# Requantising FFN activations on VectorE, with an f16 second layer and a layer-norm scaling on ScalarE

## Chip, cores, metric

The kernel runs on one core of a Trainium2 chip. The metric is device time in microseconds of one execution of the whole program, lower is better. The engines are TensorE (PE), VectorE (DVE), ScalarE (ACT), GpSimd (POOL) and SyncE (SP, which issues all DMAs).

## What is computed

One layer of a metaformer on x of shape 2 x 384 x 384 x 96:

```
x = x + conv(ln_c(x))           # sparse attention in 16x16 windows
t = x as tokens of 96 channels
t = t + ffn(ln_t(t))
```

The conv part takes each window of 256 tokens, picks 64 tokens for each of 6 heads by a router (top-k of sigmoid logits), runs attention among them, weighs by the router value, projects and scatters back. The FFN part emulates low-precision floats: `q_mul` rounds to 5 exponent and 2 mantissa bits (fp8e5), `q_acc` to 5 and 10 (f16):

```
def _qlinear(x, W, b):
    y = q_acc(einsum('bsk,nk->bsn', q_mul(x), q_mul(W)))
    return q_acc(y + q_mul(b))
h = relu(_qlinear(x, W1, b1))     # 96 -> 384
y = _qlinear(h, W2, b2)           # 384 -> 96
```

## The kernel before

The work is cut into 576 units of two windows (512 tokens, four tiles of 128 tokens). Eight units form a group for the top-k part, whose ranks travel through DRAM. The engines run one software pipeline: `schedule` calls a function `slot(z, on, ...)` on every engine for z = -1 to 602, and the letters in `on` say which stages the slot has. In slot z, with LEAD = 24: P is the first layer norm of unit z+1, Q its router logits, A and N gather and multiply for unit u = z-24, B is the attention of unit b = z-25, D the second layer norm of d = z-26, C the first FFN layer of c = z-27, E the second FFN layer and the output of e = z-28. The keyword arguments (s, q, i, r, a, f, p) are the per-group steps, in slots 8g to 8g+4; a slot without them is called plain here. The group loop is unrolled over eight slots, and its back edge lies between slots 8g+7 and 8g+8.

Nothing is planned at run time: each engine executes its slot in the written order and waits on semaphores, so the order on an engine is what the code below says. All tiles around the change are single buffers.

The second layer norm and the FFN go like this, by the names in the profile (some tiles share a prefix in it: `xn2` is shown as `xn` with fp8e5 output, `xc2` as `xc`, L426):

- DVE adds the attention result to `xr` (L678), takes statistics (`st2` L692, `mv2` L706), and writes `var` (L712, L715). ScalarE makes `est` from `var`, POOL refines it to `rstd` (L412 to L442).
- POOL: `z` (L408) and `xr` (L417) finish unit e; `xc2` (L426) and `xc` (L437) subtract the means of the second and first norm; `xn2` (L448) scales `xc2` into fp8; `xn` (L455), `hi` (L456) and `lo` (L460, both into `nx`) are the first norm of the next unit. `lo` waits for `hi`. This is POOL's order in a slot.
- TensorE transposes `xn2` (L829) in the next slot; ScalarE evacuates it as `xq`; TensorE multiplies by `w1q` (L810); ScalarE evacuates `h16`; DVE adds the bias and applies relu, `hb` (L657), three pieces of 512 per slot, by `biased(k)`.
- ScalarE casts each piece of `hb` into `hq` (fp8e5) by `squeezed(k)`, the last of them as the last instruction of its slot. TensorE reads all of `hq` in the second layer (L837) of the next slot, ahead of the transposes of `pr` (L848).
- ScalarE evacuates `y16`, POOL adds the bias (`z`) and the residual.

DVE's order at the end of a slot is: `att_l`, `hb` 0, `top` (L632), `hb` 1, two `sel` (L644), `vals` (L637), `hb` 2, in slots 8g+2 also `mask` (L615). The next slot begins with `mx` (L663), `val` and `sc` (L667), on which ScalarE's exponential `pr` waits; then `xr`, statistics, `selt` (L721), `rcp` (L727), `gain` (L729) and so on. `rcp` waits for TensorE's L857, which needs `prt`, the evacuated transpose of `pr`.

Of the kernel before, what the change touches and what calls it, by code (L numbers as in the profile page):

```python
# [5 lines left out]
BATCH, SIDE, C = 2, 384, 96  # L6
# [14 lines left out]
LEAD = 3 * GU  # L21
# [2 lines left out]
XRING = 40  # L24
NRING = 32
PRING = 4


def metaformer_layer(nc, x, wq_t, wk_t, wv, wo_t, projw_t, projb, wr, w1_t, b1, w2_t, b2,
                     ident_d, iota_d, slot_no_d, half_d, valcol_d, out):  # L30
    f32, f16, f8 = mybir.dt.float32, mybir.dt.float16, mybir.dt.float8e5
    ALU = mybir.AluOpType
    ACT = mybir.ActivationFunctionType
    AX = mybir.AxisListType
# [9 lines left out]
    with ExitStack() as ctx:  # L44
        def sb(name, shape, dt=f32):
            return ctx.enter_context(nc.sbuf_tensor(name, shape, dt))
# [19 lines left out]
        w1f = sb("w1f", [C, HID])  # L66
        w1q = sb("w1q", [C, HID], f8)
        w2f = sb("w2f", [128, 3, C])
        w2q = sb("w2q", [128, 3, C], f8)
        b1f = sb("b1f", [128, 3])  # L70
        b1q8 = sb("b1q8", [128, 3], f8)
        b1q = sb("b1q", [128, 3])
# [20 lines left out]
        rstd = sb("rstd", [128, 2, 4])  # L93
# [42 lines left out]
        xq = sb("xq", [C, 512], f8)  # L136
        h16 = sb("h16", [128, 3, 512], f16)
        hb = sb("hb", [128, 3, 512], f16)
        hq = sb("hq", [128, 3, 512], f8)
        y16 = sb("y16", [128, 4, C], f16)  # L140
        z16 = sb("z16", [128, 4, C], f16)

# [43 lines left out]
        def prior(eng, semaphore, count):  # L186

            if not isinstance(count, int) or count > 0:
                eng.wait_ge(semaphore, count)

        def apart(eng):

            eng.sem_inc(passed, 1)
# [157 lines left out]
        def _(pool):  # L351
# [39 lines left out]
            def slot(z, on, s=None, q=None, i=None, r=None, f=None, a=None, p=None):  # L391
                if s is not None:
                    pool.wait_ge(ex_done, s + 1)
                    apart(pool)
                    nc.gpsimd.tensor_scalar(ex[:], ex[:], 1.0, None, ALU.add).then_inc(exp1_done, 1)
                if i is not None:
                    order_sigmoids(i)
                if f is not None:
                    send_ranks(f)
                if a is not None:  # L400
                    attach_sigmoids(a)

                e, d, n = z - LEAD - 4, z - LEAD - 2, z + 1
                norm = "P" in on or "D" in on
                if "E" in on:
                    pool.wait_ge(y2_evac, e + 1)
                    prior(pool, out_done, e)
                    nc.gpsimd.tensor_tensor(z16[:], y16[:], b2q[:].unsqueeze(1).broadcast_to([128, 4, C]), ALU.add)\  # L408
                        .then_inc(z_done, 1)
                if norm:  # L410
                    pool.wait_ge(est_done, z + 2)
                    nc.gpsimd.tensor_tensor(sq[:], est[:], est[:], ALU.mult).then_inc(sq_done, 1)  # L412
                if "E" in on:
                    pool.wait_ge(z_done, e + 1)
                    apart(pool)
                    res = at(xr, e, XRING).rearrange("p o n -> p (o n)")
                    nc.gpsimd.tensor_tensor(res, res, z16[:].rearrange("p t c -> p (t c)"), ALU.add)\  # L417
                        .then_inc(out_done, 1)
                if norm:
                    pool.wait_ge(sq_done, z + 2)  # L420
                    nc.gpsimd.tensor_tensor(err[:], sq[:], var[:], ALU.mult).then_inc(err_done, 1)
                if "D" in on:
                    pool.wait_ge(mv2_done, d + 1)
                    prior(pool, xn2_done, d)
                    apart(pool)
                    nc.gpsimd.tensor_tensor(xc2[:], at(xr, d, XRING).rearrange("p o (t c) -> p (o t) c", t=4),  # L426
                                            mv2[:, :, 0:1].broadcast_to([128, 4, C]), ALU.subtract)\
                        .then_inc(xc2_done, 1)
                if norm:
                    pool.wait_ge(err_done, z + 2)  # L430
                    apart(pool)
                    nc.gpsimd.tensor_scalar(fix[:], err[:], -0.5, 1.5, ALU.mult, ALU.add).then_inc(fix_done, 1)
                if "P" in on:
                    pool.wait_ge(mv1_done, n + 1)
                    prior(pool, nh_done, n)
                    apart(pool)
                    nc.gpsimd.tensor_tensor(xc[:], at(xr, n, XRING).rearrange("p o (t c) -> p (o t) c", t=4),  # L437
                                            mv1[:, :, 0:1].broadcast_to([128, 4, C]), ALU.subtract)\
                        .then_inc(xc_done, 1)
                if norm:  # L440
                    pool.wait_ge(fix_done, z + 2)
                    nc.gpsimd.tensor_tensor(rstd[:], fix[:], est[:], ALU.mult).then_inc(rstd_done, 1)  # L442
                    pool.wait_ge(rstd_done, z + 2)
                if "D" in on:
                    pool.wait_ge(xc2_done, d + 1)
                    prior(pool, xt2_done, d)
                    apart(pool)
                    nc.gpsimd.tensor_tensor(xn2[:], xc2[:], rstd[:, 1].unsqueeze(2).broadcast_to([128, 4, C]),  # L448
                                            ALU.mult, saturate=False).then_inc(xn2_done, 1)
                if "P" in on:  # L450
                    pool.wait_ge(xc_done, n + 1)
                    prior(pool, xnt_done, n)
                    scale = rstd[:, 0].unsqueeze(2).broadcast_to([128, 4, C])
                    hi, lo = (at(nx, n, NRING)[:, :, k].rearrange("p o t c -> p (o t) c")[:, :, 0:C] for k in range(2))
                    nc.gpsimd.tensor_tensor(xn[:], xc[:], scale, ALU.mult).then_inc(xn_done, 1)  # L455
                    nc.gpsimd.tensor_tensor(hi, xc[:], scale, ALU.mult).then_inc(nh_done, 1)  # L456
                    pool.wait_ge(nh_done, n + 1)
                    pool.wait_ge(xn_done, n + 1)
                    apart(pool)
                    nc.gpsimd.tensor_tensor(lo, xn[:], hi, ALU.subtract).then_inc(split_done, 1)  # L460
# [4 lines left out]
        def _(act):  # L465
# [9 lines left out]
            nc.scalar.activation(wop[0:C, :], bank[2][0:C, 0:C], ACT.Copy).then_inc(weights, 1)  # L475

            def slot(z, on, s=None, q=None, i=None, r=None, f=None, a=None, p=None):
                u, b, c, e = z - LEAD, z - LEAD - 1, z - LEAD - 3, z - LEAD - 4

                def gathered(k):  # L480
                    act.wait_ge(xg_done[k], u + 1)
# [8 lines left out]
                def hidden(k):  # L490
                    act.wait_ge(h_done[k], c + 1)
                    prior(act, hb_done[k], c)
                    evac(h16[:, k, :], bank[6 + k % 2][:], h_evac[k])

                def squeezed(k):
                    act.wait_ge(hb_done[k], c + 1)
                    prior(act, y2_done, c)
                    apart(act)
                    evac(hq[:, k], hb[:, k], hq_ready)

                if s is not None:
                    act.wait_ge(lg_evac, (s + 1) * GU)
# [47 lines left out]
                if "B" in on:  # L550
                    act.wait_ge(at_done, b + 1)
                    evac(ats[0:C, :], bank[4][0:C, :], at_evac)
                if "C" in on:
                    squeezed(0)
                if "Q" in on:
                    act.wait_ge(lgt_done, z + 1)
                    prior(act, lg_done, z)
# [12 lines left out]
                if i is not None:  # L570
# [1 line left out]
                    prior(act, mask_done, i)  # L572
                    evac(vals[:].rearrange("r (n e) -> r e n", e=2),
                         bank[3][0:ROWS, 0:TOK].rearrange("r (e n) -> r e n", e=2), vals_ready)
                if "C" in on:
                    squeezed(1)
                if "Q" in on:
                    act.wait_ge(lg_done, z + 1)
                    if "R" in on or s is not None or q is not None or i is not None:
                        act.wait_ge(ex_done, (z - GU) // GU + 1)  # L580
                    dst = logit[:, bass.ds(z % GU * 2, 2)].rearrange("p w e h -> p (w e) h")
                    evac(dst, bank[5][:, 128:256].rearrange("p (t m) -> p t m", t=4)[:, :, 0:HEADS], lg_evac)
                if "C" in on:
                    squeezed(2)

            schedule(act, slot)

# [1 line left out]
        def _(dve):  # L589
# [1 line left out]
            dve.wait_ge(const_in, 16 * 16)  # L591
            V.tensor_copy(ident8[:], ident[:], saturate=False)
            V.tensor_copy(w1q[:], w1f[:], saturate=False)
            V.tensor_copy(w2q[:], w2f[:], saturate=False)
            V.tensor_copy(b1q8[:], b1f[:], saturate=False)
            V.tensor_copy(b2q8[:], b2f[:], saturate=False).then_inc(cast, 1)
            dve.wait_ge(cast, 1)
            dve.wait_ge(seed, 2)
            V.tensor_copy(b1q[:], b1q8[:])
            V.tensor_copy(b2q[:], b2q8[:]).then_inc(weights, 1)  # L600
            dve.wait_ge(weights, 4)
            dve.wait_ge(zeroed, 7)
# [48 lines left out]
            def slot(z, on, s=None, q=None, i=None, r=None, f=None, a=None, p=None):  # L651
                u, b, d, c = (z - LEAD - k for k in range(4))

                def biased(k):
                    prior(dve, hq_ready, 3 * c)
                    dve.wait_ge(h_evac[k], c + 1)
                    V.tensor_scalar(hb[:, k, :], h16[:, k, :], b1q[:, k:k + 1], 0.0, ALU.add, ALU.max)\  # L657
                        .then_inc(hb_done[k], 1)
# [95 lines left out]
                    replace(z - GU - 3)  # L754
                if "C" in on:
                    biased(2)
                if r is not None:
                    find_kept(r)

# [3 lines left out]
        def _(pe):  # L763
# [49 lines left out]
            def slot(z, on, s=None, q=None, i=None, r=None, f=None, a=None, p=None):  # L813
# [16 lines left out]
                                        start=True, stop=True)  # L830
                    last.then_inc(xt2_done, 1)
                if "E" in on:
                    pe.wait_ge(hq_ready, 3 * e + 3)
                    apart(pe)
                    for t in range(4):
                        for k in range(3):
                            last = T.matmul(bank[7][:, t * C:(t + 1) * C], hq[:, k, t * 128:(t + 1) * 128],  # L837
                                            w2q[:, k, :], start=k == 0, stop=k == 2)
                    last.then_inc(y2_done, 1)
# [130 lines left out]
```

## Time and profile before

| | us |
|---|---|
| median of 3 runs | 7027.28 (7017.33 to 7029.62) |
| profiled execution, its span | 7011.3 |
| median of the runs less this span | 16.0 |
| POOL `xn2` L448, 576 times | 533.5 |
| ScalarE `hq`, 1728 times | 1070.7 |
| TensorE L837, 6912 matmuls | 413.0 |

The profile is of one execution. Its span goes from the first to the last instruction. The table's lower part is busy time of groups of instructions, which overlap with other engines; it is no share of the time of the program.

### The profile page before, as it was taken

The page shows a single profiled execution, that of the slowest core. Times are in us where ns is not written, and L with a number is a line of the kernel's source. Part 1 is how long each engine was busy: PE and PEld are TensorE (multiplying, and loading weights), DVE is VectorE, ACT ScalarE, POOL GpSimd, SP SyncE. Part 2 cuts the span into 40 slices and gives each one's busy share as a digit, 9 for nine tenths or more (in the row PEclk, how much of TensorE's full clock was granted, in tenths as well). Part 3 has the DMA queues.
Part 4 walks back from the last instruction along what each step waited for, and adds up shares of the span by engine and source line. Part 5 has one row for each costly group of instructions (what it writes and reads, how often), then busy time and mean ns, then how long its engine had stood idle before and what let it go on. Part 6 is the DMA issues. An engine that isn't in the chain of part 4 may idle for free.

```text
span 7011.3 us, 233100 instructions
## 1 busy us (share of the span) xinstructions
PE 5745.2 (82%) x60782; PEld 4483.9 (64%) x60782; DVE 6422.4 (92%) x21679; ACT 5290.5 (75%) x14314; POOL 4909.3 (70%) x7537
## 2 busy tenths in 40 slices
PE   5888888888888888888888888888888888888887
PEld 3666666666666666666666666666666666666666
DVE  4999999999999999999999999999999999999987
ACT  3777777777777777777777777777777777777777
POOL 7767766777777777767677777677776777776754
PEclk9999999999999999999999999999999999999998
DMA  2222222222222222222222222222222322222221
GB/s 63 87 87 85 88 86 83 88 85 88 86 85 86 87 87 87 87 85 85 87 88 86 87 86 85 87 87 86 86 86 84 88 85 88 86 85 86 87 74 61
DMA packets 520252, 594.32 MB, mean 85 GB/s; under 512 B 69072, under 2 KB 445104, under 8 KB 518864
## 3 DMA queue, kind: packets, MB, share of 16 engines
q1 hardware_dynamic: 518864, 577.85, 27.4%
q8 instruction: 622, 10.19, 0.6%
q14 instruction: 766, 6.28, 0.3%
HBM read 340.48 MB, written 116.79 MB: 65 GB/s over the span
## 4 chain that ended last, share of the span: by engine, by line
DVE 35%; issue 23%; PE 15%; ACT 10%; POOL 6%; DMA 4%; SPq 4%; DVEq 3%; POOLq 1%; ACTq 0%
PE bank L821 5%; DVE sel L644 5%; DVE gain L729 4%; DVE att_h L738 4%; DVE att L732 4%; PE bank L857 4%; ACT xg L467 3%; DVE hb L657 3%; DVE selt L721 2%; ACT vs L518 2%; DMA xr<-in_x 2%; DVE top L632 2%; DVE vals L637 2%; ACT prt L467 2%; PE bank L918 2%
## 5 line engine op out<-in xcount | busy, mean ns | idle before, releaser
L408 POOL TENSOR_TENSOR z<-y,b2q 128x384 f16<-128x384 f16 x576 | 525.8, 913 | 1571.0 <-ACT y L467 1571.0
L467 ACT ACTIVATE hq<-hb 128x512 fp8e5<-128x512 f16 x1728 | 1070.7, 622 | 263.9 <-DVE hb L657 262.5
L821 PE MATMUL bank<-sel,nx_u 128*102 128x384 f16 x4608 | 971.1, 360 | 328.9 <-issue 244.3
L783 PE MATMUL bank<-xg,bilin 102*102 102x128 f32 x6912 | 991.5, 280 | 0.7 <-ACT xg L467 0.7
L467 ACT ACTIVATE h<-bank 128x512 f16<-128x512 f32 x1728 | 972.5, 600 | 4.5 <-PE bank L810 1.3
L821 PEld LDWEIGHTS bank<-sel,nx_u 128*102 128x102 f16 x4608 | 595.9, 139 | 588.5 <-issue 414.8
L644 DVE TENSOR_TENSOR sel<-iota,pos_t 128x768 f16<-128x768 f16 x1152 | 898.5, 818 | 0.0
L783 PEld LDWEIGHTS bank<-xg,bilin 102*102 102x102 f32 x6912 | 809.5, 169 | 60.4 <-issue 1.3
L657 DVE TENSOR_SCALAR hb<-h,b1q 128x512 f16<-128x512 f16 x1728 | 837.9, 486 | 6.1 <-ACT h L467 6.1
L795 PE MATMUL bank<-gs,xg 102*64 102x81 f32 x13824 | 756.3, 245 | 16.0 <-issue 16.0
L884 PE MATMUL bank<-selt,att_h 128*32 128x256 f16 x3456 | 305.5, 284 | 566.1 <-DVE att_l L741 566.0
L467 ACT ACTIVATE ats<-bank 96x512 f32<-96x512 f32 x576 | 341.3, 593 | 564.0 <-PE bank L884 564.0
L467 ACT ACTIVATE xg<-bank 102x384 f32<-102x384 f32 x1152 | 549.4, 477 | 271.6 <-PE bank L821 269.4
L795 PEld LDWEIGHTS bank<-gs,xg 102*64 102x64 f32 x13824 | 566.1, 139 | 250.4 <-issue 250.4
L455 POOL TENSOR_TENSOR xn<-xc,rstd 128x384 f32<-128x384 f32 x576 | 696.2, 1209 | 2.3 <-POOL rstd L442 0.3
L918 PE MATMUL bank<-wop,ats 97*128 97x96 f32 x4608 | 678.6, 293 | 3.0 <-ACT ats L467 0.7
L460 POOL TENSOR_TENSOR nx<-xn,nx 128x384 f32 (+1 forms) x576 | 511.9, 889 | 170.8 <-POOL nx L456 170.8
L918 PEld LDWEIGHTS bank<-wop,ats 97*128 97x128 f32 x4608 | 596.4, 202 | 48.6 <-ACT ats L467 6.7
L857 PE MATMUL bank<-vs,prt 128*128 128x68 f32 x3456 | 509.6, 284 | 141.4 <-ACT prt L467 137.8
L448 POOL TENSOR_TENSOR xn<-xc,rstd 128x384 fp8e5<-128x384 f32 x576 | 533.5, 926 | 120.7 <-POOL rstd L442 120.7
L467 ACT ACTIVATE gs<-bank 102x384 f32<-102x384 f32 x1152 | 572.5, 497 | 49.0 <-PE bank L783 6.3
L741 DVE TENSOR_TENSOR att_l<-att,att_h 128x192 f16<-128x192 f32 x576 | 591.1, 1026 | 19.8
(97 smaller groups left out, 15264.9 us busy)
## 6 DMA issues: line engine op xcount, KB each, us to landing
pos_b<-pos_scratch SPq DMA_DIRECT2D x1152, 192.0 KB, 3.4
nx_u<-nx SPq DMA_DIRECT2D x576, 204.0 KB, 2.2
xr<-in_x SPq DMA_DIRECT2D x1152, 96.0 KB, 2.4
out<-xr SPq DMA_DIRECT2D x1152, 96.0 KB, 2.2
pos_scratch<-posr SPq DMA_DIRECT2D x72, 48.0 KB, 1.7
w1f<-in_w_t SPq DMA_DIRECT2D x1, 144.0 KB
w2f<-in_w_t SPq DMA_DIRECT2D x1, 144.0 KB
iota<-in_iota SPq DMA_DIRECT2D x1, 96.0 KB
```

Source lines behind the costliest of these rows:

```text
L408: nc.gpsimd.tensor_tensor(z16[:], y16[:], b2q[:].unsqueeze(1).broadcast_to([128, 4, C]), ALU.add)\
L448: nc.gpsimd.tensor_tensor(xn2[:], xc2[:], rstd[:, 1].unsqueeze(2).broadcast_to([128, 4, C]), ALU.mult, saturate=False).then_inc(xn2_done, 1)
L455: nc.gpsimd.tensor_tensor(xn[:], xc[:], scale, ALU.mult).then_inc(xn_done, 1)
L467: nc.scalar.activation(dst, src, ACT.Copy, saturate=False if dst.dtype == f8 else None).then_inc(done, 1)
L644: last = V.tensor_tensor(sel[:, w], iota[:].unsqueeze(1).broadcast_to([128, 2, KEEP, HEADS]), ranks.unsqueeze(2).broadcast_to([128, 2, KEE ...
L657: V.tensor_scalar(hb[:, k, :], h16[:, k, :], b1q[:, k:k + 1], 0.0, ALU.add, ALU.max)\
L741: V.tensor_tensor(att_l[:], att[:], att_h[:], ALU.subtract).then_inc(att_split, 1)
L783: last = T.matmul(bank[k][0:CX, n * 2 * KEEP:(n + 1) * 2 * KEEP], bilin[:, h, :], by_window[:, h % 2, :, h // 2, :], start=True, stop=True)
L795: last = T.matmul(bank[2][64 * h2:64 * h2 + 64, m * SV:(m + 1) * SV], xg[:, h2, m, :], gs[:, m // PAIRS, m % PAIRS * 2 + h2, :], start=Tru ...
L821: last = T.matmul(bank[k][0:CX, 0:HEADS * KEEP], nx_u[:, n % 2, 2 * k + n // 2, :], sel[:, k, n // 2].rearrange("p j h -> p (j h)"), start ...
L857: last = T.matmul(bank[3][:, m * 68:(m + 1) * 68], prt[:, m, :], vs[:, m].rearrange("p a b d -> p (a b d)"), start=True, stop=True)
L918: last = T.matmul(bank[4][:, t * C:(t + 1) * C], ats[:, t * 128:(t + 1) * 128], wop[:], start=True, stop=True)
```

## The change

ScalarE no longer casts `hb` to fp8. Instead DVE rounds the f16 values to two mantissa bits in place of a cast: it reads the f16 bit patterns of all three pieces as unsigned 16-bit integers, adds 1.5 x 2^31 and subtracts it again. Where the sum is held as a 32-bit float its last place is worth 256, so the pattern is rounded to a multiple of 256, which is what a float with two mantissa bits keeps of the pattern. The result stays f16, so the second layer's weights `w2q` are now f16 too (rounded to fp8 first). `hq_ready` counts one per unit in place of three. The scaling `xn2` goes from POOL, in front of `xn`, to the end of ScalarE's slot, as four activations with a scale per partition. All else is the same.

```diff
+TO_256 = 1.5 * 2.0 ** 31
...
-        w2q = sb("w2q", [128, 3, C], f8)
+        w2q8 = sb("w2q8", [128, 3, C], f8)
+        w2q = sb("w2q", [128, 3, C], f16)
...
-        hq = sb("hq", [128, 3, 512], f8)
+        hq = sb("hq", [128, 3, 512], f16)
...
@@ POOL
                     pool.wait_ge(fix_done, z + 2)
+                    if "D" in on:
+                        prior(pool, xn2_done, d)
+                    apart(pool)
                     nc.gpsimd.tensor_tensor(rstd[:], fix[:], est[:], ALU.mult).then_inc(rstd_done, 1)
                     pool.wait_ge(rstd_done, z + 2)
-                if "D" in on:
-                    pool.wait_ge(xc2_done, d + 1)
-                    prior(pool, xt2_done, d)
-                    apart(pool)
-                    nc.gpsimd.tensor_tensor(xn2[:], xc2[:], rstd[:, 1].unsqueeze(2).broadcast_to([128, 4, C]),
-                                            ALU.mult, saturate=False).then_inc(xn2_done, 1)
@@ ScalarE
-                def squeezed(k):
-                    act.wait_ge(hb_done[k], c + 1)
-                    prior(act, y2_done, c)
-                    apart(act)
-                    evac(hq[:, k], hb[:, k], hq_ready)
...
-                if "C" in on:
-                    squeezed(0)
...
-                if "C" in on:
-                    squeezed(1)
...
-                if "C" in on:
-                    squeezed(2)
+                if "D" in on:
+                    act.wait_ge(xc2_done, d + 1)
+                    act.wait_ge(rstd_done, z + 2)
+                    prior(act, xt2_done, d)
+                    apart(act)
+                    for t in range(4):
+                        last = nc.scalar.activation(xn2[:, t, :], xc2[:, t, :], ACT.Copy, scale=rstd[:, 1, t:t + 1],
+                                                    saturate=False)
+                    last.then_inc(xn2_done, 1)
@@ DVE
-            V.tensor_copy(w2q[:], w2f[:], saturate=False)
+            V.tensor_copy(w2q8[:], w2f[:], saturate=False)
...
+            V.tensor_copy(w2q[:], w2q8[:])
...
                 if "C" in on:
                     biased(2)
+                    for k in range(3):
+                        dve.wait_ge(hb_done[k], c + 1)
+                    prior(dve, y2_done, c)
+                    V.tensor_scalar(hq[:].bitcast(u16), hb[:].bitcast(u16), TO_256, TO_256, ALU.add, ALU.subtract)\
+                        .then_inc(hq_ready, 1)
                 if r is not None:
                     find_kept(r)
@@ TensorE
                 if "E" in on:
-                    pe.wait_ge(hq_ready, 3 * e + 3)
+                    pe.wait_ge(hq_ready, e + 1)
```

## Rows read from the trace of the kernel before

**Rows 1.** The page: busy time of each engine, share of the span, instructions.

```profile
PE 5745.2 (82%) x60782; PEld 4483.9 (64%) x60782; DVE 6422.4 (92%) x21679; ACT 5290.5 (75%) x14314; POOL 4909.3 (70%) x7537
```

**Rows 2.** The list of waits, whole span: total us, times, longest us.

```profile
PE bank L884 <- DVE att_l L741: 566.0, 574, 2.0
...
DVE rcp L727 <- PE bank L857: 320.5, 128, 5.1
```

**Rows 3.** DVE in order of time, one plain slot: start, us, instruction.

```profile
3048.47 0.20 DVE L727 RECIPROCAL rcp<-bank 128x6 f32<-128x6 f32 x1
...
3052.65 1.65 DVE L644 TENSOR_TENSOR sel<-iota,pos_t 128x768 f16<-128x768 f16 x2
...
3054.62 0.52 DVE L657 TENSOR_SCALAR hb<-h,b1q 128x512 f16<-128x512 f16 x1
3055.05 0.56 DVE L663 TENSOR_REDUCE mx<-bank 128x6 f32<-128x384 f32 x1
...
3058.72 0.62 DVE L721 TENSOR_SCALAR selt<-pos_b,slot_no 128x1536 f16<-128x1536 f16 x1
3059.37 0.20 DVE L727 RECIPROCAL rcp<-bank 128x6 f32<-128x6 f32 x1
3059.60 0.66 DVE L729 TENSOR_TENSOR gain<-rcp,val 128x6 f32<-128x6 f32 x1
```

**Rows 4.** POOL in order of time, the same slot.

```profile
3052.99 0.89 POOL L448 TENSOR_TENSOR xn<-xc,rstd 128x384 fp8e5<-128x384 f32 x1 [0.21 <-POOL rstd L442]
3053.84 1.14 POOL L455 TENSOR_TENSOR xn<-xc,rstd 128x384 f32<-128x384 f32 x1
3054.95 0.87 POOL L456 TENSOR_TENSOR nx<-xc,rstd 128x384 f32 x1
3056.11 0.89 POOL L460 TENSOR_TENSOR nx<-xn,nx 128x384 f32 x1 [0.30 <-POOL nx L456]
3059.34 0.91 POOL L408 TENSOR_TENSOR z<-y,b2q 128x384 f16<-128x384 f16 x1 [2.33 <-ACT y L467]
```

**Rows 5.** ScalarE in order of time, the same slot.

```profile
3054.43 0.19 ACT L467 ACTIVATE logit<-bank 128x24 f32<-128x24 f32 x1 [0.28 <-PE bank L923]
3055.27 0.63 ACT L467 ACTIVATE hq<-hb 128x512 fp8e5<-128x512 f16 x1 [0.65 <-DVE hb L657]
3055.81 0.47 ACT L467 ACTIVATE xg<-bank 102x384 f32<-102x384 f32 x1
3056.24 0.52 ACT L510 ACTIVATE pr<-sc 128x384 f32<-128x384 f32 x1
...
3057.03 0.85 ACT L518 ACTIVATE vs<-bank 64x48 f32<-64x48 f32 x4
```

**Rows 6.** TensorE in order of time, the same slot.

```profile
3056.07 0.67 PE L837 MATMUL bank<-w2q,hq 128*128 128x96 fp8e5 x12
```

**Rows 7.** Single DVE lines, whole span: duration ns min/median/max.

```profile
L657 DVE TENSOR_SCALAR hb<-h,b1q x1728: 326/514/999, 172.8 to 7002.7; 128x512 f16<-128x512 f16 x192
...
L644 DVE TENSOR_TENSOR sel<-iota,pos_t x1152: 530/552/1240, 134.6 to 6968.2; 128x768 f16<-128x768 f16 x192
...
L721 DVE TENSOR_SCALAR selt<-pos_b,slot_no x576: 605/620/1339, 149.8 to 6983.4; 128x1536 f16<-128x1536 f16 x185, 128x1536 f16 x7
```

**Rows 8.** DVE in order of time, slots 8g to 8g+2.

```profile
3095.76 0.20 DVE L727 RECIPROCAL rcp<-bank 128x6 f32<-128x6 f32 x1 [3.09 <-PE bank L857]
...
3120.81 0.20 DVE L727 RECIPROCAL rcp<-bank 128x6 f32<-128x6 f32 x1 [1.45 <-PE bank L857]
...
3127.39 0.91 DVE L615 TENSOR_SCALAR mask<-vals 96x256 f32<-96x256 f32 x1
```

**Rows 9.** TensorE in order of time, the same slots.

```profile
3090.25 1.81 PE L821 MATMUL bank<-sel,nx_u 128*102 128x384 f16 x8 [3.27 <-issue]
...
3111.12 0.30 PE L884 MATMUL bank<-selt,att_h 128*32 128x256 f16 x3 [1.98 <-DVE att_l L741]
```

**Rows 10.** Stretches: busy us (count) of PE, PEld, DVE, ACT, POOL; granted clock; DMA.

```profile
3108.00:3120.00 12.00, 10.02 (x91) 7.96 (x89) 11.04 (x39) 7.16 (x19) 8.33 (x14) 0.72 0.17 52
```

More of the change, by code:

```diff
@@ L31, in metaformer_layer @@
     f32, f16, f8 = mybir.dt.float32, mybir.dt.float16, mybir.dt.float8e5
+    u16 = mybir.dt.uint16
     ALU = mybir.AluOpType
@@ L477, in slot @@
             def slot(z, on, s=None, q=None, i=None, r=None, f=None, a=None, p=None):
-                u, b, c, e = z - LEAD, z - LEAD - 1, z - LEAD - 3, z - LEAD - 4
+                u, b, d, c, e = (z - LEAD - k for k in range(5))
                 def gathered(k):
@@ L654, in biased @@
                 def biased(k):
-                    prior(dve, hq_ready, 3 * c)
+                    prior(dve, hq_ready, c)
                     dve.wait_ge(h_evac[k], c + 1)
```

## Prediction

> **What bounds the kernel now.** I read the engine shares first [rows 1]: VectorE (DVE) is busy for 92% of the span, ten points above TensorE, so the first question is whether DVE ever waits. The list of waits answers it [rows 2]: nearly all of DVE's idle time stands before one instruction, the reciprocal `rcp`, which waits for TensorE 128 times for 320.5 us in total. That is 128 of 576 units; in the other slots DVE runs from instruction to instruction. The order of time of one plain slot shows what fills it. From `selt` at 3058.72 DVE goes on to `rcp` at 3059.37 with 0.03 us between [rows 3]. A plain slot is 10.9 us long, as two `rcp` in a row show (3048.47 and 3059.37).
>
> The same rows beside those of POOL show a second thing: DVE is slowed by POOL. `gain`, 6 elements per partition, is issued at 3059.60 and ends at 3060.26, when POOL's `z` (3059.34, 0.91 us) has ended [rows 3, 4]. The two `sel` take 1.65 us and end 0.4 us after POOL's `xn2`; the last `hb` (3054.62) ends 0.16 us after POOL's `xn`. So POOL operations and these DVE operations exclude one another, and one of the pair waits for the whole of the other. The Trainium skill ("SBUF — State Buffer", Who interferes with whom) describes this as an exclusive lock on a shared port pair that DVE takes for two SBUF inputs or a two-port mode; the trace agrees.
>
> Last, I read the two places where DVE does wait. At the back edge of the group loop TensorE stands still for 3.27 us before its first matmul (released by nothing the profile shows), and `rcp` waits 3.09 us; in slot 8g+2 it waits 1.45 us [rows 8, 9]. The second wait follows a TensorE gap of 1.98 us before L884, and in that stretch the granted clock is 0.72 [rows 9, 10], which means part of it at 1.2 GHz in place of 2.4.
>
> **The added DVE operation.** `hq` is one tensor_scalar over 128x1536 elements of two bytes, in and out in SBUF. The nearest row is `selt`: the same operation class, the same 1536 elements of two bytes, 620 ns in the median, 605 at least, 1339 at most (when POOL holds it up) [rows 7]. I take 0.62 us. What the trace doesn't show is integer patterns in a tensor_scalar. From above I bound that by `mx`, which takes 0.56 us for 384 elements with no speed-up at all, about 1.85 us for 1536; from below by 0.605.
>
> Where does it stand? Right behind the last `hb` and ahead of `mx` of the next slot. Today `hb` at 3054.62 and `mx` at 3055.05 overlap: 0.43 us from start to start for 0.52 us of duration [rows 3]. `hq` must wait for `hb`, so: 0.52 + 0.03 (the gap between `rcp` and the dependent `gain`) = 0.55 to its start, and 0.55 more until `mx` can start under its tail (0.62 less an overlap of some 0.07 to 0.09). Together 1.10 instead of 0.43: **0.67 us per slot**.
>
> **Behind it.** `mx` and `sc` are late by 0.67, so ScalarE's `pr`, which started at 3056.24 right after `sc`, is late by as much, and with it the chain `pr`, `vs`, `prt`, TensorE's L857, `rcp`. That chain and DVE's own (`xr`, the statistics, `selt`) reach `rcp` at the same moment today and both move by 0.67. POOL's `z` follows ScalarE's `y` [rows 4], which follows `prt`, so POOL moves too and its phase to DVE stays. So I expect no new wait before `rcp` in plain slots.
>
> **What is removed from POOL.** `xn2` (0.89 us) goes; `xn` takes its place at 3052.99, `hi` that of `xn`, `lo` that of `hi`. DVE's second `sel` was held up by `xn2` and will be held up by `xn`; the last `hb` was held up by `xn` and will be by `hi`. DVE gains nothing by it: 0. If the cover were gone the other way, that is the rival below. For `hq` itself the issue order is decisive. `hi` should end at 3054.98 in the old time; `lo` starts 0.30 us behind `hi` today (3054.95 + 0.87 to 3056.11, [rows 4]), so at 3055.28. `hb` ends at 3055.14, so `hq` starts at 3055.17, 0.11 us ahead. Then `lo` waits for `hq`, and nobody waits for `lo` (POOL idles 2.33 us before the next `z`).
>
> **ScalarE.** Three `hq` of 0.62 us go and four `xn2` of 96 elements come. Four `vs` of 48 elements take 0.85 us together, and `pr` with 384 takes 0.52 [rows 5]; per piece I take 0.25, 1.0 for the four. They can start when `logit` ends (3054.62) and end at 3055.6, before `xg` at 3055.81, which today stands behind the last `hq`. TensorE reads `xn2` right ahead of L837, which starts at 3056.07 [rows 6]. Cost 0; below it no gain, since `pr` waits for DVE. If it took over 0.2 us longer it would meet `xg`, but `pr` still has 0.67 of room.
>
> **Second layer in f16.** Twelve L837 matmuls take 0.67 us, a spacing near 0.055 us. They need `hq` at about 3056.0; `hq` ends at 3055.8, so TensorE isn't late. If f16 weights loaded at half the pace, 12 x 0.055 = 0.6 us more would still fit ahead of `pr`, which is now 0.67 later; only the 128 slots in which `rcp` waits for TensorE would pay, at most 77 us. I take 0. The Trainium skill ("TensorE: Matmul & The Clock Gate", Weight-path perf modes) has fast weight loads read four fp8 or two 16-bit weights at a time, which speaks against this edit; by it the sum would rise by up to those 77 us.
>
> **Which slots pay.** Per group of eight:
> - The `hq` ahead of the back-edge stall is absorbed: 3.09 becomes 2.4. 72 slots at 0.
> - The one ahead of the 1.45 us wait is absorbed as well: 128 - 72 = 56 slots at 0.
> - In slot 8g+2 `mask` follows the last `hb`, and now stands behind `hq`. Today it takes 0.91 us because `hi` holds it up [rows 8]. It may run free behind `hq` (then the slot pays about 0) or wait for `lo`, 0.7; besides, ScalarE's `vals` and `logit` wait for `mask`, and TensorE for them, so a gap over 2 us may appear on TensorE and lower the clock as above: up to 1.4. I take 0.6: 72 x 0.6 = 43 us.
> - All others: 576 - 72 - 56 - 72 = 376 x 0.67 = 252 us.
>
> Sum 295 us. The profiled span is 7011.3, the median of the runs 7027.3, 16 us around it; the changed kernel comes to a span of 7306 and a time of **7322 us**, 4.2% slower.
>
> **Rivals.**
> - *`lo` gets ahead of `hq`.* The margin is 0.11 us, and DVE has four waits to pass before `hq`. Then `hq` costs up to 1.34 [rows 7], 0.7 more per slot: 376 x 1.37 = 515, plus 72 x 0.9 = 65: 7607 us. By the Trainium skill ("SBUF — State Buffer", Who interferes with whom), who issues first keeps the pair for the whole instruction. For it: the margin is thin. Against: both start points hang on the end of `hi`.
> - *Integer patterns don't run at the fast pace.* At half of it, `hq` takes 1.0 us: 376 x 1.07 + 45 = 447, 7474 us. With none, 1.85: 376 x 1.9 + 56 x 0.5 + 86 = 828, 7855 us.
> - *TensorE's clock drops in plain slots.* Its gap before L884 (566.0 us in 574 waits, 1.0 in the mean, [rows 2]) is joined by one of 0.67 before `pr` is transposed. If half of the plain slots had a stretch at the lower level, at the 1.45 us of [rows 8] less the 0.67 now open, that adds 190 x 0.8 = 150: 7472 us.
> - *Faster: the shorter POOL frees DVE.* If POOL's last three operations fell between DVE's and not under them, the two `sel` would take 2 x 0.55 less the overlap, 1.02 in place of 1.65, and two of the three `hb` 0.33 in place of 0.52 [rows 3, 7]: 1.0 us against 0.67, 376 x 0.33 = 124 us less: 6903 us. It decides from 0.67 us per slot on. Against it: each of the three keeps a POOL operation in the same place.
> - *Nothing measurable*, because hold-ups and cost cancel: 7027 us.
>
> **Numbers.** My forecast 0.58; `lo` first 0.17; slow integers 0.07; clock 0.10; faster 0.05; nothing 0.03. The forecast's own span is 7250 (0.60 per slot, nothing before `mask`) to 7400 (1.4 before `mask`, part of the 77 us). The range must reach the clock case and `lo` first: 7240 to 7610, which leaves out some 0.12. A difference within 0.2%, 14 us, is about what a measurement can't tell from no change: faster 0.05, same 0.03, slower 0.92.
>
> **What would show it.** `hq` on DVE at 0.62 us (1.3: `lo` was first; 1.0 or 1.85: slow integers); `mx` starting 1.10 us behind the last `hb`; plain slots of 11.6 us; the waits of `rcp` down to about 2.4 and 0.8 us; `sel` still with a mean near 818 ns; POOL's `lo` longer by some 0.5 us; ScalarE's `xn2` ending before `xg`; L837 still at 0.67. I would be wrong if `sel` or `hb` became shorter, if the granted clock fell in plain slots, or if DVE showed waits that aren't there today.

## Result and the profile after

The changed kernel takes 7611.5 us (median of 4 runs, 7606.4 to 7615.1) against 7028.5 us before: ratio 1.084, 95% interval 1.082 to 1.085. That is 583 us more. The forecast was 7322 us, its range ended at 7610; the rival in which `lo` gets ahead of `hq` had 7607 us. The profiled execution has a span of 7607.4 us and a time of 7609.3 us.

First DVE in order of time in two plain slots of the changed kernel; it answers to [rows 3].

```profile
3001.14 0.20 DVE L725 RECIPROCAL rcp<-bank 128x6 f32<-128x6 f32 x1
...
3005.32 1.65 DVE L642 TENSOR_TENSOR sel<-iota,pos_t 128x768 f16<-128x768 f16 x2
...
3007.30 0.51 DVE L655 TENSOR_SCALAR hb<-h,b1q 128x512 f16<-128x512 f16 x1
3008.01 1.26 DVE L758 TENSOR_SCALAR hq<-hb 128x1536 uint16<-128x1536 uint16 x1 [0.20 <-DVE hb L655]
3009.19 0.54 DVE L661 TENSOR_REDUCE mx<-bank 128x6 f32<-128x384 f32 x1
...
3012.85 0.62 DVE L719 TENSOR_SCALAR selt<-pos_b,slot_no 128x1536 f16<-128x1536 f16 x1
3013.49 0.20 DVE L725 RECIPROCAL rcp<-bank 128x6 f32<-128x6 f32 x1
```

And POOL in the same slot, answering to [rows 4].

```profile
3005.54 1.02 POOL L455 TENSOR_TENSOR xn<-xc,rstd 128x384 f32<-128x384 f32 x1
3006.52 1.14 POOL L456 TENSOR_TENSOR nx<-xc,rstd 128x384 f32 x1
3007.96 0.89 POOL L460 TENSOR_TENSOR nx<-xn,nx 128x384 f32 x1 [0.30 <-POOL nx L456]
3013.46 0.91 POOL L411 TENSOR_TENSOR z<-y,b2q 128x384 f16<-128x384 f16 x1 [4.61 <-ACT y L467]
```

`hq` takes 1.26 us and not 0.62. The last `hb` ends at 3007.81, `hq` starts at 3008.01, 0.20 us later, and POOL's `lo` has started at 3007.96. `lo` runs its usual 0.89 us to 3008.85, and `hq` ends 0.42 us after that. Everything else has the durations of before: `sel` 1.65, `selt` 0.62, `rcp` directly behind it. The plain slot is 12.35 us long (3001.14 to 3013.49) against 10.90: 1.45 us more. From the last `hb` to `mx` it is 1.89 us where it was 0.43, and the difference of 1.46 is the whole of it.

The line of `hq` (duration in ns, min/median/max) shows that this is not this slot alone; 559 is what it takes unhindered. Over the whole trace 412 of the 576 `hq` take more than 1.1 us, and they are exactly the 412 that start while a `lo` is running. The other 164 take 0.56: nearly all those of the slots 8g+1 and 8g+2, where `hq` and `lo` lie otherwise, and of the last slots of the program, which have no `lo`.

```profile
L758 DVE TENSOR_SCALAR hq<-hb x576: 559/1255/1264, 176.9 to 7599.6; 128x1536 uint16<-128x1536 uint16 x192
```

The list of waits (total us, times, longest) answers to [rows 2].

```profile
POOL z L411 <- ACT y L467: 2325.1, 570, 8.9
...
ACT pr L504 <- DVE sc L665: 545.6, 447, 1.7
...
PE bank L824 <- issue: 201.0, 66, 3.6
...
DVE mx L661 <- issue: 125.3, 66, 2.6
...
DVE rcp L725 <- PE bank L860: 53.0, 109, 2.0
```

POOL's `z` waits 2325 us for `y` in all, and 4.61 us in the plain slot above, where it was 2.33 [rows 4]; ScalarE has a new wait of `pr` for `sc`: the other engines wait for DVE. `rcp` waits 53 us in place of 320: the late `hq` used up that room. A part of it turned up at the back edge as 125 us ahead of `mx`, released by nothing the profile shows; before the change that wait was 34 us.

ScalarE and TensorE in the same plain slot, and TensorE at the end of slot 8g+2:

```profile
3007.30 1.17 ACT L579 ACTIVATE xn<-xc,rstd 128x96 fp8e5<-128x96 f32 x4
3008.37 0.47 ACT L467 ACTIVATE xg<-bank 102x384 f32<-102x384 f32 x1
3010.36 0.52 ACT L504 ACTIVATE pr<-sc 128x384 f32<-128x384 f32 x1 [1.52 <-DVE sc L665]
```

```profile
3009.42 0.67 PE L840 MATMUL bank<-w2q,hq 128*128 128x96 f16 x12 [0.41 <-DVE hq L758]
...
3089.48 0.40 PE L832 MATMUL bank<-ident,xn 128*96 128x128 fp8e5 x4 [2.60 <-ACT xn L579]
```

The four `xn2` (shown as `xn`) take 1.17 us and end 0.10 us after `xg` has started, so `xg` follows right behind them; `pr` isn't touched by it, since it waits 1.52 us for `sc`. L837 (here L840) still takes 0.67 us. In slot 8g+2, though, TensorE waits 2.60 us for `xn2`, which stands behind `logit` and `vals` on ScalarE, and `vals` waits for `mask`.

DVE in the slots that were not plain, and three stretches with the granted clock in the third column from the right (busy us and counts of PE, PEld, DVE, ACT, POOL before it), answering to [rows 10]:

```profile
3070.59 2.37 DVE L642 TENSOR_TENSOR sel<-iota,pos_t 128x768 f16<-128x768 f16 x2
...
3086.68 0.98 DVE L613 TENSOR_SCALAR mask<-vals 96x256 f32<-96x256 f32 x1
```

```profile
3013.00:3025.00 12.00, 9.46 (x105) 7.03 (x103) 11.63 (x37) 8.21 (x26) 7.33 (x11) 1.00 0.27 79
...
3086.00:3089.50 3.50, 0.90 (x7) 0.46 (x6) 3.30 (x8) 1.75 (x7) 1.28 (x1) 1.00 0.28 88
...
3093.00:3097.00 4.00, 4.00 (x24) 3.07 (x25) 3.46 (x8) 2.37 (x7) 3.91 (x8) 0.50 0.08 22
```

In the stretch of plain slots the clock is at its full level, 2.4 GHz. From `rcp` to `rcp` between slots 8g+4 and 8g+7 it is 0.97 to 1.00 in the mean and 0.86 at least, where it was 1.00 throughout before, so it falls in some of them only. Around slot 8g+2 it is still 1.00 in the stretch with the 2.60 us gap, in which TensorE is busy for 0.90 of 3.50 us, and 0.50, that is 1.2 GHz, from 3093 to 3097.

To see who pays, I took the time from one `rcp` to the next in the order of time, in the mean over 57 to 65 groups (us; the last column is for a group of eight):

```
slots                 0-1    1-2    2-3    3-4    4-5    5-6    6-7    7-0   group
before              12.29  12.44  12.15  10.89  10.90  10.90  10.90  15.22   95.69
changed kernel      13.68  13.12  13.41  12.26  12.33  12.35  12.34  14.88  104.38
e1 (below)          12.78  13.08  13.32  11.72  11.48  11.49  11.48  14.89  100.24
e12 (below)         11.54  10.72  12.75  11.28  10.30  10.27  10.28  14.72   91.86
```

Per group it is 8.7 us more, times 72 is 626 us; the span grew by 596, since the slots at the ends of the program have fewer stages.

### The profile page after: what moved, and what is told of

The parts are those of the page before. It is cut to its first block and busy times, and to the rows that moved or that the text cites. A ratio compares the mean times of both kernels' runs of the same rounds, so it can differ in the third digit from the quotient of the medians.

```text
span 7607.4 us, 232681 instructions
## 1 busy us (share of the span) xinstructions
PE 5944.0 (78%) x60782; PEld 4576.7 (60%) x60782; DVE 7079.4 (93%) x22256; ACT 5055.2 (66%) x14890; POOL 4439.8 (58%) x6961
## 5 line engine op out<-in xcount | busy, mean ns | idle before, releaser
L824 PE MATMUL bank<-sel,nx_u 128*102 128x384 f16 x4608 | 988.3, 365 | 308.7 <-issue 201.0
L786 PE MATMUL bank<-xg,bilin 102*102 102x128 f32 x6912 | 1043.0, 290 | 0.7 <-ACT xg L467 0.7
L642 DVE TENSOR_TENSOR sel<-iota,pos_t 128x768 f16<-128x768 f16 x1152 | 976.2, 886 | 0.0
L786 PEld LDWEIGHTS bank<-xg,bilin 102*102 102x102 f32 x6912 | 858.3, 178 | 58.1 <-issue 1.3
L655 DVE TENSOR_SCALAR hb<-h,b1q 128x512 f16<-128x512 f16 x1728 | 815.9, 473 | 6.1 <-ACT h L467 6.0
L758 DVE TENSOR_SCALAR hq<-hb 128x1536 uint16<-128x1536 uint16 x576 | 608.8, 1057 | 117.4 <-DVE hb L655 117.2
L579 ACT ACTIVATE xn<-xc,rstd 128x96 fp8e5<-128x96 f32 x2304 | 673.9, 363 | 8.3 <-POOL rstd L448 1.5
L504 ACT ACTIVATE pr<-sc 128x384 f32<-128x384 f32 x576 | 299.8, 521 | 547.7 <-DVE sc L665 545.6
L460 POOL TENSOR_TENSOR nx<-xn,nx 128x384 f32 (+1 forms) x576 | 537.0, 932 | 178.5 <-POOL nx L456 178.5
L456 POOL TENSOR_TENSOR nx<-xc,rstd 128x384 f32 (+1 forms) x576 | 633.5, 1100 | 0.0
```

Of the source, the lines that this page charges most:

```text
L579: last = nc.scalar.activation(xn2[:, t, :], xc2[:, t, :], ACT.Copy, scale=rstd[:, 1, t:t + 1], saturate=False)
L642: last = V.tensor_tensor(sel[:, w], iota[:].unsqueeze(1).broadcast_to([128, 2, KEEP, HEADS]), ranks.unsqueeze(2).broadcast_to([128, 2, KEE ...
L758: V.tensor_scalar(hq[:].bitcast(u16), hb[:].bitcast(u16), TO_256, TO_256, ALU.add, ALU.subtract)\
L786: last = T.matmul(bank[k][0:CX, n * 2 * KEEP:(n + 1) * 2 * KEEP], bilin[:, h, :], by_window[:, h % 2, :, h // 2, :], start=True, stop=True)
L824: last = T.matmul(bank[k][0:CX, 0:HEADS * KEEP], nx_u[:, n % 2, 2 * k + n // 2, :], sel[:, k, n // 2].rearrange("p j h -> p (j h)"), start ...
```

## Experiments

Three theories were put to the test. Theory A: `hq` loses a race. POOL's `lo` and `hq` exclude one another; both are released by the end of `hi`, `lo` 0.30 us behind it, `hq` by way of the last `hb` and its own waits, 0.05 us later still. Theory B: `hq` is slow whenever POOL is at work, in whatever order. Theory C: the move of `xn2` off POOL is the cause, since it shifts POOL's last operations. Ratios are to runs of the kernel before on the same chip, whose medians were 7022, 7021 and 7013 us in the three batches (e1 to e4; e5 to e8; the rest); differences between kernels in microseconds are those of their medians, and across batches up to some 15 us of them belong to the batch (7028 against 7013 for the same kernel).

### e1: the waits of hq in another order

```diff
+                    prior(dve, y2_done, c)
+                    for k in range(2):
+                        dve.wait_ge(hb_done[k], c + 1)
                     biased(2)
-                    for k in range(3):
-                        dve.wait_ge(hb_done[k], c + 1)
-                    prior(dve, y2_done, c)
+                    dve.wait_ge(hb_done[2], c + 1)
                     V.tensor_scalar(hq...
```

> The changed kernel with three of the four waits ahead of hq (y2, hb 0, hb 1) moved in front of the last hb; only the wait for the last hb stands between them. Nothing is left out. Theory A (hq loses to POOL's lo by hundredths of a microsecond, because its waits take 0.21 us from the end of hb): the gap falls to under 0.12 us, hq takes 0.56 us instead of 1.26, plain slots fall from 12.35 to about 11.55 us, time about 7300 us. Theory B (hq is held up by POOL in any order, or slow by itself when POOL is at work): hq stays at 1.26, time over 7550 us.

Measured: 7338.7 us, ratio 1.045 (1.043 to 1.047). DVE and POOL in order of time:

```profile
3013.52 0.51 DVE L655 TENSOR_SCALAR hb<-h,b1q 128x512 f16<-128x512 f16 x1
3014.06 0.56 DVE L759 TENSOR_SCALAR hq<-hb 128x1536 uint16<-128x1536 uint16 x1
3014.54 0.55 DVE L661 TENSOR_REDUCE mx<-bank 128x6 f32<-128x384 f32 x1
```

```profile
3012.75 1.14 POOL L456 TENSOR_TENSOR nx<-xc,rstd 128x384 f32 x1
3014.19 1.18 POOL L460 TENSOR_TENSOR nx<-xn,nx 128x384 f32 x1 [0.30 <-POOL nx L456]
```

The gap between `hb` and `hq` fell from 0.20 to 0.03 us. `hq` goes first and takes 0.56, and now `lo` takes 1.18 and not 0.89, which nobody waits for. None of the 576 `hq` takes more than 0.564 us. Three waits that were fulfilled anyway cost 273 us where they stood. 4.5% slower is near the 4.2% forecast, in part by luck: slot by slot the forecast was off by more, with both signs ("Why the prediction was wrong").

### e2: lo later, DVE untouched

```diff
                     pool.wait_ge(xn_done, n + 1)
-                    apart(pool)
+                    for _ in range(4):
+                        apart(pool)
```

`apart` is one increment of a semaphore that nobody waits for.

> The changed kernel, DVE untouched; on POOL three more semaphore increments stand ahead of lo, so POOL does more and starts lo later. Theory A: lo starts more than 0.05 us later, hq goes first and takes 0.56 us behind an unchanged gap of 0.21 us, plain slots of about 11.65 us, time about 7350 us although only work was added. Theory B: 7610 us or above, hq at 1.26.

Measured: 7401.6 us, ratio 1.053 (1.051 to 1.055).

```profile
3023.89 0.56 DVE L759 TENSOR_SCALAR hq<-hb 128x1536 uint16<-128x1536 uint16 x1 [0.20 <-DVE hb L656]
```

```profile
3022.40 1.14 POOL L456 TENSOR_TENSOR nx<-xc,rstd 128x384 f32 x1
3024.08 1.12 POOL L461 TENSOR_TENSOR nx<-xn,nx 128x384 f32 x1 [0.54 <-POOL nx L456]
```

`lo` starts 0.54 us behind `hi` in place of 0.30, `hq` has its old gap of 0.20 and 0.56 us. POOL does more work and the kernel is 210 us faster than the changed one. Theory B is out: here too POOL is at work beside `hq`, and none of the 576 takes more than 0.565 us. What matters is who starts first.

### e9: three waits in place of four

```diff
+                    prior(dve, y2_done, c)
                     biased(2)
                     for k in range(3):
                         dve.wait_ge(hb_done[k], c + 1)
-                    prior(dve, y2_done, c)
```

> The changed kernel with only the wait for y2 moved in front of the last hb; the three waits for hb stay between hb and hq. It looks for the edge between the 0.21 us of four waits (hq held up) and the 0.04 us of one (hq free). If each wait costs the same, the gap is 0.15 us; hb ends 0.14 us behind hi, so hq would be ready 0.29 us behind hi, 0.01 us ahead of lo, and could go either way: 7380 us if free, 7560 us if held up. If the waits for the two earlier hb, long fulfilled, cost nothing, the gap is near 0.10 us or below and the time 7350 us.

Measured: 7406.6 us, ratio 1.055 (1.053 to 1.058).

```profile
3052.69 0.51 DVE L655 TENSOR_SCALAR hb<-h,b1q 128x512 f16<-128x512 f16 x1
3053.34 0.56 DVE L758 TENSOR_SCALAR hq<-hb 128x1536 uint16<-128x1536 uint16 x1
```

```profile
3051.92 1.14 POOL L456 TENSOR_TENSOR nx<-xc,rstd 128x384 f32 x1
3053.36 1.28 POOL L460 TENSOR_TENSOR nx<-xn,nx 128x384 f32 x1 [0.30 <-POOL nx L456]
```

The gap is 0.14 us, and `hq` starts at 3053.34, `lo` at 3053.36: 0.02 us ahead is enough for 0.56 us. In the changed kernel it starts 0.05 us behind and takes 1.26. In 6 of the 576 units of e9 `lo` does get ahead, and these 6 are the only ones in which `hq` takes over 1.1 us. Moving the one wait for `y2`, some 0.06 us, is worth 205 us of time. The Trainium skill ("SBUF — State Buffer", Who interferes with whom) says that issue order decides who is blocked, for the whole instruction; e9 beside the changed kernel agrees, to 0.07 us.

### e3: xn2 back on POOL

```diff
+                if "D" in on:
+                    ...
+                    nc.gpsimd.tensor_tensor(xn2[:], xc2[:], ...)          # POOL, ahead of xn
-                    for t in range(4):
-                        last = nc.scalar.activation(xn2[:, t, :], ...)    # ScalarE
```

> The changed kernel with xn2 back on POOL in front of xn (rounding on DVE and f16 second layer kept). Theory A: hi now follows xn at once and is under way when hq is issued some 0.35 us behind it, so hq is held up by hi: about 1.05 us, plain slots of 12.1 us, time about 7500 us. Theory C (moving xn2 to ScalarE is what costs, since it shifts POOL's last operations): hq takes 0.56 us and the time is about 7320 us.

Measured: 7488.6 us, ratio 1.066 (1.064 to 1.068).

```profile
3003.75 0.89 DVE L752 TENSOR_SCALAR hq<-hb 128x1536 uint16<-128x1536 uint16 x1 [0.20 <-DVE hb L649]
```

```profile
3003.36 0.87 POOL L459 TENSOR_TENSOR nx<-xc,rstd 128x384 f32 x1
```

`hi` is 0.39 us old when `hq` is issued, so `hq` waits for the rest of it: 0.89 us. Theory C fails as the whole cause: with `xn2` on either engine `hq` is held up, by `hi` or by `lo`. But it has a share: the move made the hold-up longer, 1.26 in place of 0.89, and cost 123 us here.

### e4: f16 second layer alone

```diff
-        w2q = sb("w2q", [128, 3, C], f8)
+        w2q8 = sb("w2q8", [128, 3, C], f8)
+        w2q = sb("w2q", [128, 3, C], f16)
-        hq = sb("hq", [128, 3, 512], f8)
+        hq = sb("hq", [128, 3, 512], f16)
```

The fp8 rounding of `hb` is left out in it.

> The kernel before with hq and w2q in f16 and nothing else changed: ScalarE copies hb to hq in f16, so the rounding of the activations to two mantissa bits is left out. It prices the f16 operands of the second layer alone. Forecast 7028 us within 0.2%, L837 at 0.67 us per twelve. The rule that f16 weights load at half the pace of fp8: up to 77 us more, 7105 us, in the slots in which rcp waits for TensorE.

Measured: 7022.1 us, ratio 1.000 (0.999 to 1.001). The weight loads of the second layer, with busy us and mean ns:

```profile
L839 PEld LDWEIGHTS bank<-w2q,hq 128*128 128x128 f16 x6912 | 353.2, 102 | 24.0 <-issue 23.5
```

Before, with fp8, they took 356.4 us, 102 ns each. Neither the load nor the time depends on the type here. By the Trainium skill ("TensorE: Matmul & The Clock Gate", Weight-path perf modes) a fast weight load reads four fp8 or two 16-bit weights at a time; a slower f16 load, which the prediction weighed on the strength of it, doesn't show in this stage.

### e5: xn2 on ScalarE alone

```diff
-                    nc.gpsimd.tensor_tensor(xn2[:], xc2[:], ...)          # POOL
+                    for t in range(4):                                    # ScalarE, behind the third hq
+                        last = nc.scalar.activation(xn2[:, t, :], ...)
```

> The kernel before with only the third part of the change: xn2 on ScalarE behind the third hq cast, which stays there in fp8. Nothing is left out. If the room on ScalarE is what the prediction took it for (it moved the casts away first), the four xn2 (1.17 us together in the changed kernel) now stand between the last hq and xg, pr is late by about 1.1 us and with it rcp: plain slots of 12.0 us, time about 7450 us, with rcp waiting for TensorE in plain slots. Rival: ScalarE has room for both, and the shorter POOL leaves DVE alone more often: 7028 us or below.

Measured: 7368.5 us, ratio 1.050 (1.048 to 1.052). ScalarE:

```profile
3067.05 0.63 ACT L464 ACTIVATE hq<-hb 128x512 fp8e5<-128x512 f16 x1 [0.66 <-DVE hb L663]
3067.58 1.15 ACT L588 ACTIVATE xn<-xc,rstd 128x96 fp8e5<-128x96 f32 x4
3068.64 0.47 ACT L464 ACTIVATE xg<-bank 102x384 f32<-102x384 f32 x1
3069.01 0.51 ACT L507 ACTIVATE pr<-sc 128x384 f32<-128x384 f32 x1
```

```profile
DVE rcp L733 <- PE bank L863: 721.1, 507, 5.4
```

The four `xn2` stand between `hq` and `xg`. `pr` starts 1.96 us behind the start of the last `hq`, where it was 0.97 [rows 5], `rcp` now waits for TensorE in 507 units where it was 128 [rows 2], and plain slots take 11.9 us. So the casts had to leave ScalarE for this move to be free there. Taken alone, this part costs 5%; the rest of the change without it costs 6.6% (e3) and both together 8.4%, so the parts are not additive.

### e6, e8, e12: who goes first elsewhere

The same kind of hold-up stands before `gain`, `att_h` and `att_l` in the kernel before. e6 adds one wait to POOL, ahead of `z`; e12 puts the same wait ahead of `xc2`; e8 puts it at the head of the slot and moves `z` and `xr` to its end.

```diff
 # e6
                     pool.wait_ge(y2_evac, e + 1)
+                    if "B" in on:
+                        pool.wait_ge(att_split, b + 1)
 # e12
                 if "D" in on:
+                    if "B" in on:
+                        pool.wait_ge(att_split, b + 1)
                     pool.wait_ge(mv2_done, d + 1)
```

> The kernel before; POOL's z waits until DVE has issued and finished att_l (one more wait, nothing left out). Theory A (each of these holds the other up for a whole operation, so order decides): gain, att_h and att_l fall from 0.66, 0.59 and 1.03 us to about 0.17, 0.31 and 0.36; POOL ends its slot later and xn2 comes late for L829, so plain slots fall from 10.9 to 10.2 us only, time about 6600 us. Theory B (DVE's long short operations aren't due to POOL): no shorter operations, and the later POOL makes it slower than 7028 us.

> The kernel before; POOL's slot begins with a wait for att_l, and z and xr go to the end of its slot, so that xn2 isn't late. Nothing is left out. Theory A: as e6, with plain slots near 9.6 us, TensorE or POOL (8.6 us of work per slot) the next bound, time about 6300 us. Theory B: 7028 us or more.

> The kernel before; only POOL's xc2 waits for att_l (z and xr stay where they are). att_l and xc2 are issued within hundredths of a microsecond today and att_l loses. Theory A: att_l falls from 1.03 to 0.36 us, xc2 starts 0.45 us later, xn2 still comes in time; plain slots of 10.2 us, time about 6600 us; at worst other operations are held up in its place and the gain is half. Theory B: POOL's delay is passed on, 7028 us or more.

Measured: e6 6755.6 us, ratio 0.962 (0.961 to 0.964); e8 7298.9, ratio 1.039 (1.037 to 1.041); e12 6711.0, ratio 0.956 (0.954 to 0.958). DVE in e6, and its largest new wait:

```profile
3046.63 0.17 DVE L731 TENSOR_TENSOR gain<-rcp,val 128x6 f32<-128x6 f32 x1
...
3047.41 0.26 DVE L740 CAST att_h<-att 128x192 f16<-128x192 f32 x1
3047.70 0.36 DVE L743 TENSOR_TENSOR att_l<-att,att_h 128x192 f16<-128x192 f32 x1
3048.17 1.04 DVE L659 TENSOR_SCALAR hb<-h,b1q 128x512 f16<-128x512 f16 x1
```

```profile
PE bank L831 <- POOL xn L450: 807.4, 507, 3.2
```

`gain` takes 0.17, `att_h` 0.26, `att_l` 0.36 us, as Theory A has it, but then the first `hb` is held up by `z` and takes 1.04, and `xn2` comes late for TensorE. In the slots 8g+4 to 8g+7 the two cancel: from `rcp` to `rcp` it is 10.96 us in the mean, where 10.2 was expected and 10.90 was the time before. The gain lies in the other slots, most of it in the first two (11.08 and 10.99 us against 12.29 and 12.44). e8 cured the late `xn2` and met another wait:

```profile
PE bank L824 <- DMA nx_u<-nx: 857.7, 380, 4.5
```

SP waits for the output of a unit before it copies `nx_u` for the next, so POOL's late `xr` delays the copy: SP waits 2686 us for `xr` in e8, 1386 before. I had not looked at that queue when I expected 6300 us. The mean granted clock is lower in e8 too, 0.91 against 0.96; no run tells apart what each of the two costs. e12, DVE and POOL:

```profile
3046.94 0.36 DVE L743 TENSOR_TENSOR att_l<-att,att_h 128x192 f16<-128x192 f32 x1
...
3047.81 0.90 DVE L659 TENSOR_SCALAR hb<-h,b1q 128x512 f16<-128x512 f16 x1
3048.63 1.01 DVE L646 TENSOR_TENSOR sel<-iota,pos_t 128x768 f16<-128x768 f16 x2
```

```profile
3047.62 0.94 POOL L428 TENSOR_TENSOR xc<-xr,mv 128x384 f32<-128x384 f32 x1 [0.66 <-DVE att_l L743]
```

`att_l` is free at 0.36, the second `hb` pays 0.90 in place of 0.58; plain slots of 10.3 us. The expectation named `att_l` alone, but the two `sel` give nearly as much: 1.01 us in place of 1.65 [rows 3]. Over the whole run `att_l` is busy for 207 us in place of 591, `sel` for 595 in place of 899. POOL's small `fix` now lies beside `sel` and is the one that waits, 1153 ns in the mean in place of 282, and no long operation of POOL holds `sel` up. Later pieces take some of it back (the last `hb` 0.74 in place of 0.52). So the 302 us of e12 can't be put down to `att_l` alone. e12 is the fastest of all kernels run.

### e10, e13: the change on those kernels

e10 is e1 with the wait of e6, e13 is e1 with that of e12.

> The changed kernel with the waits of hq reordered (as e1) and POOL's z behind att_l (as e6). On the kernel before the second edit gave 3.8%. If hq's 0.6 us per slot stay on DVE: e6's 6755 plus about 250, 7000 us. If DVE is no longer the bound there (rcp waited for TensorE in 365 of 576 units in e6) and the missing xn2 makes POOL shorter, some of it is hidden: 6850 us. Rival: hq meets one of POOL's operations, which now lie later, and is held up again: over 7200 us.

> The changed kernel with the waits of hq reordered (as e1) and POOL's xc2 behind att_l (as e12). If hq's price of 0.6 us per plain slot is independent of the rest: e12 plus about 300 us. If e12 isn't bound by DVE in every slot, less.

Measured: e10 7490.4 us, ratio 1.068 (1.066 to 1.070); e13 6884.9, ratio 0.982 (0.980 to 0.983). Waits in e10:

```profile
PE bank L835 <- ACT xn L581: 885.2, 509, 3.9
ACT xn L581 <- POOL rstd L450: 875.5, 417, 3.4
```

With `z` late, `rstd` comes late for the `xn2` on ScalarE, which stands in front of `xg` and `pr`; `hq` was held up too and takes 1.05 us in the mean. The mean granted clock is 0.87, against 0.96 before and 0.94 in e1, so a slower TensorE may have a share in the 7490 us, which no run separates. In e13 it mostly runs free (busy us, mean ns):

```profile
L761 DVE TENSOR_SCALAR hq<-hb 128x1536 uint16<-128x1536 uint16 x576 | 342.4, 594 | 19.8
```

There the change costs 174 us against e12 (6884.9 less 6711.0), less than the 300 expected. Its plain slots are 10.7 us against 10.3 in e12.

e7, e1 with POOL's order as in e8, was one step further on the road that e8 had closed:

> The changed kernel with the waits of hq reordered (as e1) and POOL's slot behind att_l with z and xr at its end (as e8). Theory A: hq costs about 0.6 us per plain slot here too if DVE is still the bound, but POOL has only 7.7 us of work and ScalarE no casts, so with TensorE as the next bound it may cost less: about 6500 us. Rival: z or xr at the end of the slot now holds hq up, 1.26 us each, over 6900 us.

Measured: 7128.5 us, ratio 1.015 (1.014 to 1.017). The rival's time came about, but not by its mechanism: `hq` takes 560 ns in the median. TensorE waits for the copy of `nx_u`, as in e8, 831 us in 405 waits, and the mean granted clock is 0.92.

## Why the prediction was wrong

- **The bound.** Right. DVE sets the plain slot, before and after, and what is added to it there is added to the slot. One reading was too broad: the 320.5 us before `rcp` are not nearly all of DVE's idle time, but a little over half of the 589 us (7011.3 less 6422.4).
- **The price of `hq` by itself.** 0.56 us and not 0.62; integer patterns run at the pace of `selt`. From `hb` to `mx` 1.02 us in e1 where 1.10 was forecast, so 0.59 per plain slot and not 0.67.
- **The step that failed: "`hb` ends at 3055.14, so `hq` starts at 3055.17, 0.11 us ahead".** It took the gap of a single wait (0.03 us, `rcp` to `gain`) for an instruction with four. The gap is 0.20 us, and each wait costs about 0.06 us (0.03, 0.14 and 0.20 for one, three and four). So `hq` comes 0.05 us behind `lo`, whose start had been forecast to the hundredth, and takes 0.7 us more in 412 of the 576 units; e1, e2 and e9 take those 0.7 us away again by the order alone. The rival named the four waits and didn't price them. For `lo` the prediction had used a measured gap of 0.30 us [rows 4], and POOL's `xn2` shows 0.21 there; gaps so much wider than 0.03 should have lowered the 0.58 to well under half.
- **POOL's order.** Right in plain slots: `sel` and the last `hb` are held up as before, by the operation one place further on, and the shorter POOL frees nothing: `sel` 1.65, `hb` 0.51. Wrong in 8g+1: there the two `sel` took 1.02 us in the mean before and take 2.34 now. The mean of one `sel` rose to 886 ns, where the forecast was 818 as before.
- **Who pays.** Roughly right in the sum, 4.55 us per group in e1 against 4.1 forecast, but by slot it was off, and the misses cancel in part (means over 67 groups). In 8g+1, where 56 of 72 were to pay nothing, e1 pays 0.64: the wait of `rcp` there did shrink, from 0.75 to 0.32 us in the mean, but `sel` costs more than that. The slot with `mask` pays 1.17 where 0.6 was forecast, and not by `mask`, which takes 0.79 us in the mean in e1 and 0.90 before. `hq` and the pieces of `hb` make up 0.61 of it, longer `gain` and `att_h` 0.34, and `rcp` waits 0.25 for TensorE in place of 0.02. At the back edge the slots even lost 0.33 us. The waits there moved: `rcp` was to wait 2.4 us, and in e1 it waits 0.48 in the mean where it was 3.57, while `mx` waits 2.46 where it was 0.50. In the changed kernel TensorE's stall there is 201 us in 66 passes, before it was 244; why it is shorter stays open.
- **ScalarE.** The four `xn2` took 1.17 us and not 1.0, and reach `xg`. Cost 0 is borne out in plain slots, where `pr` waits for DVE, and only with the casts gone (e5). In slot 8g+2 TensorE waits for `xn2`. A run with `hq` free and `xn2` on POOL, which would price the move by itself, was not made.
- **TensorE.** f16 weights cost nothing (e4). The clock nearly held in plain slots, 0.97 to 1.00 in the mean, so that rival is not what happened.
- **The range.** It ended at 7610 and the time is 7611.5. It was cut at the rival's middle value, where the rival's own spread should have been added. The rival had the mechanism right and 8.1 us per group against 8.7 measured; that its 7607 us lie within 5 us of the result is luck, as it shares the misses by slot.

## What to carry to other kernels

Where VectorE and GpSimd operations exclude one another, put the two on one time line and read the start of each to the hundredth: 0.07 us decided over 0.7 us in about three of four slots, some 3% of this kernel. Count every wait ahead of such an instruction, fulfilled ones too, and move them in front of the instruction before it. A wait that makes the engine with slack start second can pay by itself: one on POOL made this kernel 4.4% faster. But what it shifts must be followed to the end: the same wait ahead of `z` gave 3.8%, and with the work moved behind it the kernel became 3.9% slower.

## What was not expected of the hardware

- A fulfilled semaphore wait on VectorE between two dependent instructions costs about 0.06 us: gaps of 0.03, 0.14 and 0.20 us for one, three and four.
- A tensor_scalar with two immediates on 16-bit integer patterns, 128x1536, takes 0.56 us; the f16 comparison `selt` with a pointer scalar takes 0.61 at least.
- `gain`, with 6 elements, takes 0.17 us when POOL is out of the way and 0.66 when it isn't; `att_l` 0.36 and 1.03.
- Two `sel` in a row, with no wait between them, took 1.01 us with POOL's `fix` waiting beside them (e12), and 1.65 us when a long POOL operation stood in the way.
- `hq` is held up for all that is left of the POOL operation or not at all: in the changed kernel it takes 0.56 us or 1.15 and more, and never a time between.
